# Softmax attention without a value projection: exponentials correlated with the normalised rows

### What is the reference?

```python
qkv = xn @ Wqkv
q, k, v = split(qkv, 3)                      # 8 heads of 32
q = softmax(q, axis=features) * 32 ** -0.5
k = softmax(k, axis=nodes)
context = einsum('bhnd,bhne->bhde', k, v)    # 32 x 32 for each head
out = einsum('bhde,bhnd->bhne', context, q)
out = layernorm(out @ Wout) * gamma
x = x + gnn(xn, edges) + out                 # gnn: relu((h[src] + edge_attr) @ W1 + b1), summed by destination
```

### What was edited?

The values are no longer projected. The correlation of each tile now takes the normalised rows as weights and all 256 columns of exponentials as the moving side; the value weights are applied once, to the accumulated product. The exponentials move out of `xn` into a tile of their own that shares memory with `hidden_sum`, three tiles behind, and their sums are accumulated by VectorE. The division by the sums moves behind the product with `Wout`. GpSimd's iota moves behind its wait for the stored table.

```diff
-        self.v = spare[:, 2 * DIM:2 * DIM + 3 * KB * 129].rearrange("p (j b d) -> p j b d", b=KB, d=129)
         self.q_peak, self.q_sum = sb("q_peak", [P, HEADS1]), sb("q_sum", [P, HEADS1])
...
-            act.wait_ge(self.based, t + 1)
-            self.nc.scalar.activation(self.xn[:, t, 0:DIM], self.bank[:P, t % 3, 0:DIM], ACT.Copy).then_inc(self.k_kept, 1)
+            self.nc.scalar.activation(self.keys[:, t, :], self.bank[:P, t % 3, 0:DIM], ACT.Copy).then_inc(self.k_kept, 1)
...
             pe.wait_ge(self.k_exped, t + 1)
-            pe.wait_ge(self.v_kept, t + 1)
             for b in range(KB):
-                last = nc.tensor.matmul(bank[:, 2, b * DIM:b * DIM + 129], self.xn[:, t, b * 128:(b + 1) * 128], self.v[:, t % 3, b, :],
+                last = nc.tensor.matmul(bank[:, 2, b * DIM:(b + 1) * DIM], self.xn[:, t, b * 128:(b + 1) * 128], self.keys[:, t, :],
                                         start=False, stop=(t == TILES - 1), skip_group_check=True)
             last.then_inc(self.correlated, 1)
         if 0 <= n < TILES and not second:
             if n >= 1:
-                pe.wait_ge(self.v_kept, n)
                 pe.wait_ge(self.q_less, n)
-            for part in range(2):
-                for b in range(KB):
-                    last = nc.tensor.matmul(bank[:P, 0, part * DIM:(part + 1) * DIM], xn_T[:, b, tile_of(n)],
-                                            w.qkv[:, b, 2 * part * DIM:(2 * part + 1) * DIM], start=(b == 0), stop=(b == KB - 1))
-            last.then_inc(self.qv_ready, 1)
+            for b in range(KB):
+                last = nc.tensor.matmul(bank[:P, 0, 0:DIM], xn_T[:, b, tile_of(n)], w.qkv[:, b, 0:DIM], start=(b == 0), stop=(b == KB - 1))
+            last.then_inc(self.projected, 1)
         if u == self.SCALE:
             pe.wait_ge(self.q_kept, TILES)
-            pe.wait_ge(self.scaled, 1)
+            pe.wait_ge(self.k_summed, TILES + 1)
             for b in range(KB):
-                last = nc.tensor.transpose(bank[:, 1, b * 128:(b + 1) * 128], self.kv[:, b, :], self.ident[:])
-            last.then_inc(self.kv_turned, 1)
+                nc.tensor.matmul(bank[:, 1, DIM + b:DIM + b + 1], self.k_sum[:, b * 128:(b + 1) * 128], self.ones[:P, 0:1], start=True, stop=True)
+            pe.wait_ge(self.products_kept, 1)
+            for b in range(KB):
+                mine = slice(b * 128, (b + 1) * 128)
+                for f in range(KB):
+                    last = nc.tensor.matmul(bank[:, 1, mine], w.qkv[:, f, 2 * DIM + b * 128:2 * DIM + (b + 1) * 128],
+                                            self.products_T[:, f, mine], start=(f == 0), stop=(f == KB - 1))
+            last.then_inc(self.context_ready, 1)
...
-        nc.vector.memset(self.v[:, :, :, 128:129], 1.0)
+        nc.vector.memset(self.k_sum[:], 0.0).then_inc(self.k_summed, 1)
...
-                nc.vector.tensor_tensor(self.peak[:], xn[:, t, 0:DIM], self.peak[:], ALU.max).then_inc(self.peaked, 1)
+                nc.vector.tensor_tensor(self.peak[:], self.keys[:, t, :], self.peak[:], ALU.max).then_inc(self.peaked, 1)
...
-                dve.wait_ge(self.qv_ready, t + 1)
+                dve.wait_ge(self.projected, t + 1)
...
-                nc.vector.tensor_tensor(xn[:, t, 0:DIM], xn[:, t, 0:DIM], self.peak[:], ALU.subtract).then_inc(self.k_less, 1)
+                nc.vector.tensor_tensor(self.keys[:, t, :], self.keys[:, t, :], self.peak[:], ALU.subtract).then_inc(self.k_less, 1)
...
+        if 1 <= t <= TILES and not late and h == 1:
+            dve.wait_ge(self.k_exped, t)
+            dve.wait_ge(self.k_summed, t)
+            nc.vector.tensor_tensor(self.k_sum[:], self.keys[:, t - 1, :], self.k_sum[:], ALU.add).then_inc(self.k_summed, 1)
         if u == self.SCALE and h == 0:
-            kv = bank[:, 2, :].rearrange("p (b d) -> p b d", b=KB)
             dve.wait_ge(self.correlated, TILES)
-            chain.tick(nc.vector.reciprocal(self.k_share[:].unsqueeze(2), kv[:, :, 128:129]))
+            nc.vector.tensor_copy(self.products_T[:].rearrange("p f d -> p (f d)"), bank[:, 2, :]).then_inc(self.products_kept, 1)
+        if u == self.OUTS and h == 0:
+            dve.wait_ge(self.context_ready, 1)
+            chain.tick(nc.vector.reciprocal(self.k_share[:], bank[:, 1, DIM:DIM + KB]))
             chain.wait(dve)
+            dve.wait_ge(self.kv_wo_ready, 1)
             for b in range(KB):
-                last = nc.vector.tensor_scalar(self.kv[:, b, :], kv[:, b, 0:128], self.k_share[:, b:b + 1], HEAD1 ** -0.5,
+                last = nc.vector.tensor_scalar(self.kv_wo[:, b, :], bank[:, 0, b * DIM:(b + 1) * DIM], self.k_share[:, b:b + 1], HEAD1 ** -0.5,
                                                ALU.mult, ALU.mult)
-            last.then_inc(self.scaled, 1)
-        if u == self.OUTS and h == 0:
-            dve.wait_ge(self.kv_wo_ready, 1)
-            nc.vector.tensor_copy(self.kv_wo[:].rearrange("p b d -> p (b d)"), bank[:, 0, :]).then_inc(self.kv_wo_kept, 1)
+            last.then_inc(self.kv_wo_kept, 1)
...
-                if t == 0:
-                    act.wait_ge(self.prepared, 1)
-                if t >= 3:
-                    act.wait_ge(self.correlated, t - 2)
-                nc.scalar.activation(self.v[:, t % 3, :, 0:128], bank[:P, 0, DIM:2 * DIM].rearrange("p (b d) -> p b d", b=KB),
-                                     ACT.Copy).then_inc(self.v_kept, 1)
                 nc.scalar.activation(self.q[:, t % 2, :], self.q[:, t % 2, :], ACT.Exp).then_inc(self.q_exped, 1)
             if late and h == 0:
                 act.wait_ge(self.k_less, t + 1)
-                nc.scalar.activation(xn[:, t, 0:DIM], xn[:, t, 0:DIM], ACT.Exp).then_inc(self.k_exped, 1)
+                nc.scalar.activation(self.keys[:, t, :], self.keys[:, t, :], ACT.Exp).then_inc(self.k_exped, 1)
         if u == self.SCALE + 1 and h == 0:
-            act.wait_ge(self.kv_turned, 1)
+            act.wait_ge(self.prepared, 1)
+            act.wait_ge(self.context_ready, 1)
...
+                act.wait_ge(self.based, TILES)
...
+                pool.wait_ge(edge.stored, 32 * CHUNKS)
                 nc.gpsimd.iota(order_i[:], [[1, P]], base=0, channel_multiplier=0).then_inc(numbered, 1)
-                pool.wait_ge(edge.stored, 32 * CHUNKS)
...
+                        if t >= attention.BEHIND:
+                            act.wait_ge(attention.correlated, t - attention.BEHIND + 1)
+                            act.wait_ge(attention.k_summed, t - attention.BEHIND + 2)
                         nc.scalar.activation(hidden_sum[:, t, :], total[:, 0:DIM], ACT.Copy).then_inc(tile_kept, 1)
...
-        hidden_sum = p.sb("hidden_sum", [P, TILES, DIM], scope=scope)
+        sums_and_keys = p.sb("hidden_sum", [P, TILES + Attention.BEHIND, DIM], scope=scope)
+        hidden_sum, keys = sums_and_keys[:, 0:TILES], sums_and_keys[:, Attention.BEHIND:]
         with ExitStack() as edges:
-            attention = Attention(p, c, x, xn, xn_T, in_degree, w, edge.early[:P, len(EARLY):], edges)
+            attention = Attention(p, c, x, xn, xn_T, in_degree, w, edge.early[:P, len(EARLY):], keys, edges)
```

More of the change, by code:

```diff
@@ L2142, with __init__ @@
     JOIN = NORM + 1
-    def __init__(self, p, c, x, xn, xn_T, in_degree, w, spare, scope):
+    BEHIND = 3
+    def __init__(self, p, c, x, xn, xn_T, in_degree, w, spare, keys, scope):
         nc = self.nc = p.nc
-        self.ident, self.zero = c.ident, c.zero
+        self.ident, self.ones, self.zero = c.ident, c.ones, c.zero
+        self.keys = keys
         self.x, self.xn, self.xn_T, self.in_degree, self.w = x, xn, xn_T, in_degree, w
@@ L2152, in __init__ @@
         self.q = spare[:, 0:2 * DIM].rearrange("p (j d) -> p j d", d=DIM)
-        self.v = spare[:, 2 * DIM:2 * DIM + 3 * KB * 129].rearrange("p (j b d) -> p j b d", b=KB, d=129)
         self.q_peak, self.q_sum = sb("q_peak", [P, HEADS1]), sb("q_sum", [P, HEADS1])
         self.k_share = sb("k_share", [128, KB])
-        self.kv, self.heads_vk, self.kv_wo = sb("kv", [128, KB, 128]), sb("heads_vk", [128, KB, 128]), sb("kv_wo", [128, KB, DIM])
+        self.k_sum, self.products_T = sb("k_sum", [P, DIM]), sb("products_T", [128, KB, DIM])
+        self.heads_vk, self.kv_wo = sb("heads_vk", [128, KB, 128]), sb("kv_wo", [128, KB, DIM])
         self.stats = sb("stats", [P, TILES * 6])
@@ L2162, in __init__ @@
         self.peak_spread, self.peak_kept = sem("peak_spread"), sem("peak_kept")
-        self.qv_ready, self.v_kept, self.q_peaked, self.q_less = sem("qv_ready"), sem("v_kept"), sem("q_peaked"), sem("q_less")
+        self.projected, self.q_peaked, self.q_less, self.k_summed = sem("projected"), sem("q_peaked"), sem("q_less"), sem("k_summed")
         self.q_exped, self.q_ready, self.k_less, self.k_exped = sem("q_exped"), sem("q_ready"), sem("k_less"), sem("k_exped")
         self.q_turned, self.q_kept, self.correlated = sem("q_turned"), sem("q_kept"), sem("correlated")
```

(4 more changed lines are left out.)

### What does the profiler show before the change?

How to read it: one execution, slowest core, us unless ns; L and a number is a source line. 1 busy time by engine, 2 the same in 40 slices (tenths; PEclk the granted TensorE clock), 3 DMA queues, 4 the chain that set the end, 5 groups by cost and what they waited for, 6 DMA issues and landing times. The chain is left out here.

```text
span 1301.4 us, 22093 instructions
## 1 busy us (share of the span) xinstructions
PE 1130.5 (87%) x7723; PEld 910.6 (70%) x7723; DVE 652.2 (50%) x1632; ACT 470.6 (36%) x984; POOL 486.2 (37%) x530
## 2 busy tenths in 40 slices
PE   2788898998726888888999999999999889959997
PEld 2688898466526777667788888888877645548886
DVE  5877731577772432654455555544366422153332
ACT  2477720433214443543344333334343242341110
POOL 3000000203005776017776766777575000013442
PEclk9899999998857999899999999999999889978999
DMA  6000000500165332946666666666573095356551
GB/s 136 2 2 2 2 2 3 125 4 2 41 218 187 100 99 73 215 122 186 189 192 188 183 189 179 195 191 197 163 217 105 2 316 162 115 150 214 169 186 35
DMA packets 97270, 164.51 MB, mean 126 GB/s; under 512 B 15633, under 2 KB 59309, under 8 KB 96901
## 3 DMA queue, kind: packets, MB, share of 16 engines
q1 hardware_dynamic: 71669, 89.64, 23.2%
q0 software_dynamic: 25488, 73.38, 19.3%
HBM read 137.35 MB, written 27.62 MB: 127 GB/s over the span
## 5 line engine op out<-in xcount | busy, mean ns | idle before, releaser
L2450 POOL DMA_INDIRECT em_gathered<-edge_table,el_which x313 | 301.9, 964 | 120.0 <-issue 77.1
L2130 PE MATMUL em_projected<-em_w,em_attr 128*128 128x256 f32 x1188 | 268.6, 383 | 0.0
L2130 PEld LDWEIGHTS em_projected<-em_w,em_attr 128*128 128x128 f32 x1188 | 227.3, 192 | 33.5 <-DVE em_hidden L2546 1.1
L2546 DVE TENSOR_TENSOR em_hidden<-em_projected,em_gathered 128x512 f32<-128x512 f32 x149 | 102.7, 689 | 191.2 <-PE em_projected L2130 111.8
L2571 ACT ACTIVATE em_hidden<-em_hidden 128x512 f32<-128x512 f32 (+1 forms) x157 | 98.4, 628 | 244.1 <-DVE em_hidden L2546 243.1
L2983 PE MATMUL oe_banks<-oe_wd,xn_T 128*128 x432 | 98.7, 382 | 0.0
L2897 POOL DMA_INDIRECT oe_hidden<-oe_table,oo_node x27 | 26.0, 965 | 172.8 <-DVE oo_node L1703 122.7
L2983 PEld LDWEIGHTS oe_banks<-oe_wd,xn_T 128*128 128x128 f32 x432 | 81.0, 192 | 10.1
L2926 PE MATMUL oe_banks<-xn_T,oe_w 128*128 128x500 f32 x160 | 71.5, 598 | 1.1 <-DMA oe_b<-in_ffn_b_T 1.1
L669 ACT ACTIVATE nm_adj_T<-nm_banks 125x500 f16<-125x500 f32 x100 | 60.0, 604 | 22.9 <-PE nm_banks L572 19.9
L1386 POOL IOTA el_up_i<- 20x40 int32 x1 | 0.2, 162 | 179.9 <-POOLq L747 179.9
(11 more groups left out here) (523 smaller groups left out, 2286.0 us busy)
## 6 DMA issues: line engine op xcount, KB each, us to landing
em_attr<-in_edge_attr_sets SPq DMA_DIRECT2D x156, 256.0 KB, 3.7
oe_table<-state SPq DMA_DIRECT2D x20, 448.0 KB
oe_wd<-in_ffn_Wd SPq DMA_DIRECT2D x8, 1024.0 KB, 11.7
em_gathered<-edge_table,el_which POOLq DMA_INDIRECT x313, 3.6
mx_w<-in_ffn_w SPq DMA_DIRECT2D x16, 256.0 KB
state<-in_x SPq DMA_DIRECT2D x5, 448.0 KB
state<-in_x SPq DMA_DIRECT2D x1, 2240.0 KB
mx_xn_rows<-state SPq DMA_DIRECT2D x1, 2240.0 KB
```

The source lines that it names most:

```text
L2130: last = nc.tensor.matmul(into[:, n * DIM:(n + 1) * DIM], attr[:, i % ATTR_RING, (n * KB + f) * 128:(n * KB + f + 1) * 128], w[:, f, :], s ...
L2450: nc.gpsimd.indirect_dma_start(out=gathered[:, n % GATHERED, :], out_offset=None, in_=edge.table, in_offset=bass.IndirectOffsetOnAxis(ap=l ...
L2546: nc.vector.tensor_tensor(pair_slots(k), ahead[:, 0:width, :], gathered[:, at:at + width, :], ALU.add).then_inc(pre_ready, 1)
```

### How long did it take before?

| | |
|---|---|
| runs, us | 1305.17, 1298.63, 1300.94 (median 1300.94) |
| span of the profiled execution, us | 1301.4 |
| PE busy, whole span | 1130.5 us (87%) |
| PEld (weight loads) busy | 910.6 us (70%) |
| DVE busy | 652.2 us (50%) |
| ACT busy | 470.6 us (36%) |
| POOL busy | 486.2 us (37%) |
| first and last attribute projection (L2130) of the edge stage | 578.2 and 1000.4 us |

### What was predicted before the run?

The prediction took TensorE to bound the pair phase, with the gathers as nearest rival. Its terms, 18.9 - 6.6 - 1.8 = 10.5 us saved, led from a base of 1300.94 us to 1290 us, range 1284 to 1297 us.

### Faster or slower?

Faster: a run takes 0.61% less time than it did.

The changed kernel takes 1294.91 us (median of 8 runs, 1289.2 to 1297.7), the kernel before 1304.66 us in the same comparison (8 runs, 1297.72 to 1305.58). The ratio of the two is 0.9939, with a 95% interval of 0.9917 to 0.9961: 5.1 to 10.8 us less, 7.9 us in the middle, reckoned on 1300.94 us. The two medians alone lie 9.75 us apart.

The account below looks back on a forecast made before the run.

Parts of the forecast that it names:

- TensorE bounds the pair phase: Pair phase, some 650 to 885 us: TensorE busy all 40 us of a window; only there can time be given back.
- The value half of the projection: Pair phase on TensorE: removing 80 of 160 projecting matmul records was to save 18.9 us of 37.9 us.
- The widening: Pair phase on TensorE: 80 correlating records growing from 129 to 256 columns were to cost 6.6 us, 12.3 to 18.9 us.
- The ending: End of the pair phase: about twelve short records, bounded by weight loads of 0.19 us, replace two transposes, costing about 1.8 us.
- About 16 us of slack in the gathers: Gathers on GpSimd: of 27.3 us waiting for released buffers, some 16 us were slack, so a 10 us saving fits.
- jitter: TensorE and the gathers' GpSimd, then running nearly level: jitter was to cost something, with no size given.
- The additions on VectorE: VectorE: twenty additions of about 0.42 us, 8.4 us in all, were to be off the path.
- the rival: Gathers already set the pace, TensorE's saving becomes waiting, additions delay gather buffers: about 1309 us; chance of slower 0.05.
- 10.5 us were forecast for TensorE: Net saving on TensorE in the pair phase and its end: 18.9 - 6.6 - 1.8 = 10.5 us.

### Why was the forecast right in its mechanism and off in its terms?

The main cause: TensorE's matmul time sets the pair phase (from the first query projection to the last correlation), and the change takes 9.1 us out of it (227.9 to 218.8 us). That is the value projection, worth 17.3 us, less the widened correlation, which costs 8.2 us. Both prices were measured twice and add up. With the value projection put back the phase took 236.1 us, with the correlation cut to its old 129 columns 210.6 us, with both 227.8 us: 17.3 and 17.2 us for the projection, 8.2 and 8.3 us for the widening. The time as a whole followed: 1314.37, 1284.99 and 1304.25 us, where the changed kernel took 1294.91 us and the one before, timed with these three, 1303.59 us.

**TensorE bounds the pair phase, and only there is something to be had.** Right. The key phase ahead of it (the projections of the keys and their maxima), paced by the gathers, lasted 72.6 us before and 68.9 to 71.2 us in five profiles of kernels with the changed start. These five do the same work up to that point, and their spread of 2.3 us is larger than the 1.4 us between the kernel before and the changed one.

**The value half of the projection is worth 18.9 us.** Mis-sized: 17.3 us. **The widening gives 6.6 us back.** Mis-sized: 8.2 us. These two are the steps that failed, and both for one reason: busy time of a group divided by its count was taken as the price of a matmul. One tile of the kernel before shows it (start, length and count of each burst, records of one group in a row, on TensorE; L2231 correlates, L2240 and, after the change, L2238 project):

```profile
start us, us, engine line op out<-in xcount [idle before <-releaser]
...
747.66 0.61 PE L2231 MATMUL at_bank<-em_early,state 125*128 125x129 f32 x4
748.11 1.89 PE L2240 MATMUL at_bank<-at_w,xn_T 128*125 128x256 f32 x8
749.84 2.54 PE L2130 MATMUL em_projected<-em_w,em_attr 128*128 128x256 f32 x11
```

and of the changed kernel:

```profile
start us, us, engine line op out<-in xcount [idle before <-releaser]
...
745.75 1.03 PE L2231 MATMUL at_bank<-hidden_sum,state 125*128 125x256 f32 x4
746.62 1.03 PE L2238 MATMUL at_bank<-at_w,xn_T 128*125 128x256 f32 x4
747.49 4.70 PE L2130 MATMUL em_projected<-em_w,em_attr 128*128 128x256 f32 x21
```

Four narrow records have 0.61 us of busy time, but the next group starts 0.45 us after them; eight projecting records have 1.89 us, and the next start comes 1.73 us later. Each burst's last record runs on for about 0.16 us under the start of what follows. That tail is charged once to a burst, however many records it has: it makes 0.112 us for a narrow record look like 0.154, and 0.216 us for a wide one look like 0.236. By starts the tile gives 8 x 0.216 = 1.73 us before and 0.87 us after for the projection, 0.45 and 0.87 us for the correlation: 0.86 - 0.42 = 0.44 us for each tile, 8.8 us for twenty, where the phase lost 9.1 us.

The Trainium skill's page "Perfetto Trace Analysis" says, in the section on the Tensor Engine Instruction, that a matmul's end in the profile is estimated from the instruction's size and not observed; tails that reach under the next start are in keeping with that. The same page, under "Identifying the Most-Contended Engine", says that the matmul's busy share is not a good measure of how close a kernel is to its roofline, and here that share does not tell two kernels apart. These are windows from 680 to 840 us, first of the kernel with the value projection put back, then of the one with the narrow correlation:

```profile
core 0: us, PE busy (x) PEld busy (x) DVE busy (x) ACT busy (x) POOL busy (x), PEclk, DMA share, GB/s
680.00:840.00 160.00, 160.00 (x905) 130.32 (x904) 87.22 (x210) 55.66 (x125) 108.01 (x113) 1.00 0.62 183
```

```profile
core 0: us, PE busy (x) PEld busy (x) DVE busy (x) ACT busy (x) POOL busy (x), PEclk, DMA share, GB/s
680.00:840.00 160.00, 160.00 (x945) 130.44 (x944) 97.63 (x234) 62.16 (x140) 121.69 (x126) 1.00 0.67 202
```

TensorE shows 160.00 us of 160 in both, and its weight loads 130.32 and 130.44 us, though their pair phases differ by 25.5 us; what tells them apart is GpSimd's count, 113 gathers and 126.

**The ending costs about 1.8 us, twelve short records bounded by their weight loads.** From the last correlation to the first use of the finished matrix 13.0 us became 14.5 us: the size was nearly right, and partly by luck. The twelve records took 1.44 us to the next burst (876.66 to 878.10 us) where the two transposes had taken 0.27 (882.63 to 882.90), so the records cost 1.17 us; they follow each other every 0.112 us and not every 0.19. The other 0.3 us is a wait that the forecast did not have: the weight load of the first use of the matrix waits 0.5 us for VectorE, which now divides by the sums there, and the sixteen projections ahead of it take 3.72 us to the next start instead of 3.45.

**About 16 us of slack in the gathers, and jitter will cost something as the two engines run level.** The slack was right: with all of it spent, in the kernel with the narrow correlation, the phase is 17.3 us shorter than before and no gather waits beyond its issue. The loss to jitter did not appear: that kernel still gave the full 8.2 us. The forecast of 1290 us had set nothing aside for it either.

**The additions on VectorE are off the path; the rival had them delay the buffers, 1309 us.** Held, and the rival did not come: without the additions the pair phase took the same 218.8 us, and the kernel 1293.73 us.

Together: 10.5 us were forecast for TensorE, and 17.3 - 8.2 - 1.5 = 7.6 us came, close to the 7.9 us of the measured ratio. The measured 1294.91 us lies inside the range of 1284 to 1297 us. The forecast of 1290 us was reckoned from three runs of the kernel before with a median of 1300.94 us; over 8 runs it is 1304.66 us. So 3.7 of the 4.9 us between the forecast and the measured median lie in that base, and the 9.75 us between the two medians, close to the 10.5 us, do not make the two terms right: the profiles and the ratio both say less.

### What carries over to other kernels?

Price a matmul by the distance from its burst's start to the start of the next burst, not by the group's busy time over its count; the shorter the burst, the more the count misleads. Folding a projection into the accumulated product pays only the difference in columns: here each of 20 tiles saved 512 columns and took 254 back, so about half of the projection's price was gained. Columns are a price only above a floor (next section): the old correlation of 129 columns already stood on it. And look at how much slack the runner-up has: the gathers had some 17 us, the change used 9.1 of them, and 8.2 us more use it up.

### What did the runs show of the hardware?

Short f32 matmuls with weights of 128 columns have a floor of 0.112 us for each record, however few columns they stream. The narrow correlating records (129 columns) follow each other every 0.112 us, 0.45 us for four. So do the records of one column and of 128 columns in the ending of the changed kernel, at a granted clock of 1.00 (876 to 878 us):

```profile
start us, us, engine line op out<-in xcount [idle before <-releaser]
...
876.66 0.61 PE L2244 MATMUL at_bank<-ones,at_k_sum 125*128 125x1 f32 x4
877.12 1.14 PE L2249 MATMUL at_bank<-at_products_T,at_w 128*128 128x128 f32 x8
878.10 1.25 PE L2130 MATMUL em_projected<-em_w,em_attr 128*128 128x256 f32 x5
```

Four records of one column take 0.46 us to the next burst, and eight of 128 columns 0.98 us; behind the first record of each burst the starts are 0.112 us apart. A wider record costs more: 0.216 us for 256 columns. An estimate from that, 129/256 of 0.216, gives 0.109 us for 129 columns, just under the floor. What the three kinds share is a weight load for each record. Its record is about 190 ns long, but loads overlap each other: the narrow correlation's 80 have only 10.5 us of busy time together. That the load makes the floor fits all this and is not shown, as no run changed the weights alone.

The Trainium skill's page "TensorE: Matmul & The Clock Gate" gives, under "Back-to-back issue gap", N / 2.4 + 2.5 ns for an isolated warm matmul, which would be an estimated 109 ns for 256 columns; these f32 records take twice that, 0.216 us, and the measurement decides.

The granted clock sometimes falls behind a pause of TensorE, and not every time. Ahead of the pair phase TensorE waits 1.74 us for the column maxima, before and after the change alike. In the kernel before, windows of 2 us right behind that pause, and the sixteen projecting records that run there:

```profile
core 0: us, PE busy (x) PEld busy (x) DVE busy (x) ACT busy (x) POOL busy (x), PEclk, DMA share, GB/s
642.00:644.00 2.00, 2.00 (x7) 1.32 (x7) 0.00 (x0) 0.00 (x0) 1.64 (x2) 0.60 0.71 247
644.00:646.00 2.00, 2.00 (x7) 1.61 (x6) 0.00 (x0) 0.00 (x0) 1.45 (x2) 0.54 0.32 92
```

```profile
start us, us, engine line op out<-in xcount [idle before <-releaser]
...
642.50 5.35 PE L2130 MATMUL em_projected<-em_w,em_attr 128*128 128x256 f32 x16
```

and the same for the changed kernel:

```profile
core 0: us, PE busy (x) PEld busy (x) DVE busy (x) ACT busy (x) POOL busy (x), PEclk, DMA share, GB/s
...
648.00:650.00 2.00, 2.00 (x11) 1.74 (x11) 0.90 (x2) 0.18 (x1) 1.44 (x2) 1.00 0.42 125
```

```profile
start us, us, engine line op out<-in xcount [idle before <-releaser]
...
647.06 3.72 PE L2130 MATMUL em_projected<-em_w,em_attr 128*128 128x256 f32 x16
```

In the kernel before a part of the 4 us was granted 1.2 GHz, the lower of the two levels, and the sixteen projections took 5.35 us; in the changed kernel the clock stayed at 2.4 GHz and they took 3.72 us. That is 1.6 us between two profiles with the same work at that place, the size of the whole difference in the key phase. The change does not prevent it: with the correlation narrowed, a kernel with the changed start, the sixteen projections behind the same pause took 5.41 us; with the values back, with the additions left out and with the values back and the correlation narrow they took 3.72 us. Whether the change makes it rarer stays open. Over the whole key phase the granted clock averaged 0.95 in the kernel before (72.6 us), 0.98 in the changed kernel (71.2 us) and 1.00 without the additions (68.9 us), but 0.98 also with the correlation narrowed (68.9 us); so a key phase read from one profile says little about the change.
